# Another order of the stages inside a turn, and identity products placed anew

### Which function is being tuned?

```python
h = tok(x, W, b)                          # patches of 16 frames, stride 8, product with W
h = h + attn0(layernorm(h), ...)          # 2 gated products, scores, softmax, values, 2 gates
h = h + peer(layernorm(h), ...)           # queries (8 heads x 2 halves of 32), l2 norm,
                                          #   top 16 of 64 keys per half, top 16 of the pairs,
                                          #   gelu(h . down[i]) * softmax weight * up[i]
h = h + attn1(layernorm(h) + positions, Wq, bq, Wk, bk, Wv, bv)
h = h + moe(layernorm(h), ...)            # top 4 of 16 experts (128-512-128) and 2 shared ones
```

### What does the change do?

No operation of the reference changes, and neither does the length of a turn. The numbers of the stages change on all four engines, and with them the order in which an engine meets the stages of three groups. `X_IN` is the place in SyncE's list at which a group's input is asked for; it moves from 3 to 4, with the first use at 21 instead of 27. `FILL` goes from 338 products at 72 ticks to 467 at 85 ticks. The numbers of expert items (`ROUTED_AT`, paces, `DOWN_LAG`) stay, those of the shared ones start 9 ticks later.

```diff
@@ -68,62 +68,62 @@
 
 
 S = 496
-X_IN = 3
-SETUP_PE = 261
+X_IN = 4
+SETUP_PE = 286
 SETUP_ACT = 324
-SETUP_DVE = 312
-HALVE = 778
-SHARED_AT = 95
+SETUP_DVE = 346
+HALVE = 649
+SHARED_AT = 104
 ROUTED_AT = 218
 S_PACE = 10
 R_PACE = [21, 21, 12, 13, 8]
-GELU_LAG = 1
+GELU_LAG = 4
 DOWN_LAG = 21
 EVAC_LAG = 1
-TURN_LEAD = 29
-X_LEAD = 23
-W_LEAD = 11
+TURN_LEAD = 22
+X_LEAD = 22
+W_LEAD = 14
 SCATTER_START = 171
 SCATTER_PACE = 1
-FETCH_LAG = 100
+FETCH_LAG = 109
 FETCH_PACE = 9
-ADD_LAG = 12
-FILL = [(26, 19), (28, 2), (32, 2), (79, 15), (113, 2), (114, 2), (120, 8), ...]
+ADD_LAG = 5
+FILL = [(20, 21), (21, 2), (31, 2), (46, 1), (110, 14), (112, 2), (119, 2), ...]
 PE_AT = dict(
-    patch0=27, patch1=29, product=33, ln_in_a0=41, ln_back_a0=80, gated00=114, gated01=115, gated10=121,
-    gated11=130, score_row=154, values_a=165, scores_a=174, turn_probs_a=211, att_a=214, gate0=227, gate1=230,
-    ln_in_a1=260, ln_back_a1=281, queries0=289, turn_queries0=333, squares0=340, keys00=351, inputs0=354,
-    keys01=356, queries1=363, inputs1=370, inputs2=379, turn_queries1=385, inputs3=388, squares1=401, keys10=412,
-    keys11=425, inputs4=426, queries2=427, inputs5=484, inputs6=487, turn_queries2=488, inputs7=505, squares2=505,
-    keys20=514, keys21=523, cells0=551, slots0=559, sums0=614, cells1=640, slots1=671, sums1=725, cells2=752,
-    slots2=765, sums2=817, up=829, ln_in_b0=853, ln_back_b0=873, project0=878, project1=890, scores_b=920,
-    values_b=941, turn_probs_b=969, att_b=980, ln_in_b1=983, ln_back_b1=1001, logits=1011, count=1030, ranks=1045,
-    pick=1051, turn_comb=1107)
+    patch0=21, patch1=22, product=32, ln_in_a0=47, ln_back_a0=111, gated00=113, gated01=120, gated10=134,
+    gated11=135, score_row=156, values_a=165, scores_a=172, turn_probs_a=195, att_a=206, gate0=219, gate1=224,
+    ln_in_a1=260, ln_back_a1=292, queries0=294, turn_queries0=328, squares0=339, keys00=349, inputs0=350,
+    keys01=355, queries1=365, inputs1=376, inputs2=385, turn_queries1=386, squares1=406, keys10=422, inputs3=425,
+    keys11=428, queries2=438, inputs4=445, inputs5=477, inputs6=483, turn_queries2=486, inputs7=490, squares2=501,
+    keys20=514, keys21=518, cells0=547, slots0=562, sums0=622, cells1=663, slots1=673, sums1=721, cells2=755,
+    slots2=764, sums2=808, up=831, ln_in_b0=853, ln_back_b0=878, project0=881, project1=893, scores_b=921,
+    values_b=941, turn_probs_b=970, att_b=975, ln_in_b1=979, ln_back_b1=1009, logits=1010, count=1032, ranks=1041,
+    pick=1057, turn_comb=1104)
 ACT_AT = dict(
-    pieces0=10, pieces1=15, embedded=33, norm_a0=77, normed_a0=89, gated00=90, gated01=104, gated10=111,
-    gated11=134, score_inputs=141, score_row=149, values_a=161, exps_a=181, prob_turned_a=201, attended=206,
-    gate0=209, gate1=233, norm_a1=257, normed_a1=277, query_squares0=301, turned_queries0=333, half_squares0=335,
-    key_scores00=336, key_scores01=349, inputs0=355, query_squares1=356, inputs1=360, inputs2=370,
-    turned_queries1=387, half_squares1=392, inputs3=395, key_scores10=405, key_scores11=415, query_squares2=428,
-    key_indices0=432, inputs4=448, inputs5=478, inputs6=486, turned_queries2=488, half_squares2=497, inputs7=499,
-    cell_exps0=502, key_scores20=503, key_indices1=505, key_scores21=520, cell_exps1=537, cells_turned0=543,
-    cells_turned1=655, key_indices2=686, cell_exps2=703, cells_turned2=746, add_experts=833, norm_b0=854,
-    normed_b0=864, projected0=874, projected1=896, exps_b=913, values_b=940, prob_turned_b=971, add_attended=975,
-    norm_b1=986, normed_b1=996, gate_exps0=1003, gate_exps1=1030, comb_turned=1102)
+    pieces0=10, pieces1=19, embedded=37, norm_a0=93, normed_a0=100, gated00=105, gated01=117, gated10=119,
+    gated11=138, score_inputs=150, score_row=151, values_a=170, exps_a=178, prob_turned_a=187, attended=200,
+    gate0=216, gate1=231, norm_a1=280, normed_a1=282, query_squares0=298, turned_queries0=331, half_squares0=344,
+    key_scores00=353, key_scores01=354, inputs0=360, query_squares1=361, inputs1=374, turned_queries1=379,
+    inputs2=402, half_squares1=405, key_scores10=411, inputs3=424, key_scores11=427, key_indices0=430,
+    query_squares2=444, inputs4=461, inputs5=479, inputs6=481, turned_queries2=490, inputs7=492, half_squares2=498,
+    cell_exps0=501, key_scores20=503, key_indices1=510, key_scores21=519, cell_exps1=528, cells_turned0=543,
+    cells_turned1=669, key_indices2=675, cell_exps2=705, cells_turned2=747, add_experts=845, norm_b0=860,
+    normed_b0=874, projected0=885, projected1=901, exps_b=928, values_b=937, prob_turned_b=970, add_attended=976,
+    norm_b1=993, normed_b1=995, gate_exps0=1003, gate_exps1=1022, comb_turned=1104)
 DVE_AT = dict(
-    stats_a0=58, gated0=135, gated1=162, shift_a=210, sum_a=222, combine=256, stats_a1=263, query_sum0=283,
-    query_scale0=372, first_keys0=385, query_sum1=389, first_indices0=390, query_scale1=395, drop_keys0=402,
-    next_keys0=413, next_indices0=416, first_keys1=431, first_indices1=461, query_sum2=463, drop_keys1=469,
-    query_scale2=480, first_pairs0=488, next_keys1=497, next_indices1=498, next_pairs0=514, weigh0=523,
-    first_pairs1=551, next_pairs1=566, hot0=626, weigh1=639, first_keys2=641, own_blocks0=653, first_indices2=661,
-    drop_keys2=662, next_keys2=677, next_indices2=716, hot1=723, first_pairs2=729, next_pairs2=733, weigh2=739,
-    own_blocks1=751, hot2=769, own_blocks2=871, stats_b0=873, shift_b=912, sum_b=929, stats_b1=991,
-    shift_logits=1015, gate_probs=1022, picks=1038, tile_counts=1047, gates=1054, places=1055, weight_rows=1065,
-    pair_weights=1119)
+    stats_a0=98, gated0=146, gated1=159, shift_a=181, sum_a=224, combine=305, stats_a1=312, query_sum0=322,
+    query_scale0=383, first_keys0=413, query_sum1=416, first_indices0=418, query_scale1=430, drop_keys0=434,
+    next_keys0=435, next_indices0=444, first_keys1=472, first_indices1=475, query_sum2=476, drop_keys1=479,
+    query_scale2=479, first_pairs0=479, next_keys1=500, next_indices1=511, next_pairs0=522, weigh0=537,
+    first_pairs1=562, next_pairs1=611, hot0=629, weigh1=642, first_keys2=643, own_blocks0=645, first_indices2=665,
+    drop_keys2=667, next_keys2=676, next_indices2=709, hot1=720, first_pairs2=724, next_pairs2=751, weigh2=762,
+    own_blocks1=766, hot2=817, own_blocks2=889, stats_b0=902, shift_b=953, sum_b=968, stats_b1=995,
+    shift_logits=1022, gate_probs=1034, picks=1055, tile_counts=1064, gates=1075, places=1091, pair_weights=1113,
+    weight_rows=1116)
 POOL_AT = dict(
-    ln_a0=153, probs_a=216, ln_a1=283, query_norm0=323, half_norms0=395, query_norm1=408, half_norms1=456,
-    mask0=457, candidates0=485, query_norm2=515, candidates1=548, mask1=548, weights0=574, half_norms2=606,
-    weights1=680, candidates2=728, weights2=758, ln_b0=894, probs_b=964, ln_b1=1027)
+    ln_a0=101, probs_a=210, ln_a1=282, query_norm0=317, query_norm1=411, half_norms0=420, half_norms1=468,
+    candidates0=472, query_norm2=493, mask0=506, mask1=533, candidates1=534, weights0=569, half_norms2=583,
+    weights1=682, candidates2=719, weights2=760, ln_b0=894, probs_b=976, ln_b1=1020)
 
 
 def due(at, tick):
```

More of the change, by code:

```diff
@@ L79 @@
 R_PACE = [21, 21, 12, 13, 8]
-GELU_LAG = 1
+GELU_LAG = 4
 DOWN_LAG = 21
 EVAC_LAG = 1
-TURN_LEAD = 29
-X_LEAD = 23
-W_LEAD = 11
+TURN_LEAD = 22
+X_LEAD = 22
+W_LEAD = 14
 SCATTER_START = 171
 SCATTER_PACE = 1
-FETCH_LAG = 100
+FETCH_LAG = 109
 FETCH_PACE = 9
-ADD_LAG = 12
-FILL = [(26, 19), (28, 2), (32, 2), (79, 15), (113, 2), (114, 2), (120, 8), (129, 2), (153, 8), (164, 2), (173, 3), (210, 12), (213, 2), (226, 2), (229, 2), (259, 9), (362, 3), (378, 2), (384, 8), (400, 2), (424, 3), (483, 5), (486, 2), (487, 9), (504, 2), (522, 1), (524, 2), (528, 2), (536, 2), (558, 4), (609, 2), (610, 2), (613, 14), (625, 2), (639, 3), (660, 2), (669, 3), (706, 17), (709, 2), (722, 2), (724, 1), (751, 10), (755, 1), (776, 9), (828, 6), (880, 3), (968, 5), (979, 2), (983, 4), (1000, 13), (1024, 2), (1032, 2), (1054, 4), (1071, 3), (1106, 2), (1107, 2), (1202, 8), (1205, 2), (1218, 2), (1220, 5), (1247, 10), (1272, 9), (1324, 6), (1376, 3), (1464, 6), (1475, 2), (1479, 4), (1496, 13), (1520, 2), (1540, 5), (1546, 2), (1602, 2)]
+ADD_LAG = 5
@@ new lines @@
```

(1 more changed line is left out.)

### What does the profiler show before the change?

How to read it: one execution, slowest core, us unless ns; L and a number is a source line. 1 busy time by engine, 2 the same in 40 slices (tenths; PEclk the granted TensorE clock), 3 DMA queues, 4 the chain that set the end, 5 groups by cost and what they waited for, 6 DMA issues and landing times.

```text
span 1318.9 us, 26246 instructions
## 1 busy us (share of the span) xinstructions
PE 1121.2 (85%) x8199; PEld 912.3 (69%) x8199; DVE 925.1 (70%) x5871; ACT 656.2 (50%) x1656; POOL 736.4 (56%) x927
## 2 busy tenths in 40 slices
PE   6877788898887997989887988898988999996982
PEld 5645665676566776777766776777767788986882
DVE  1259969995999499949998599858894599623001
ACT  1233215432534476637644566556544675664561
POOL 1036125412576565247778773347787887667753
PEclk9979989898987999999799989998988989998997
DMA  3600000000002343234224433244146555765792
GB/s 102 192 1 13 1 1 1 13 1 1 2 20 92 123 133 88 73 113 124 81 82 123 130 115 97 67 134 115 55 122 194 168 178 164 240 213 180 248 299 86
DMA packets 96660, 138.00 MB, mean 105 GB/s; under 512 B 9285, under 2 KB 71176, under 8 KB 96520
## 3 DMA queue, kind: packets, MB, share of 16 engines
q0 software_dynamic: 30336, 100.85, 24.1%
q1 hardware_dynamic: 66184, 35.47, 9.5%
HBM read 112.76 MB, written 23.53 MB: 103 GB/s over the span
## 4 chain that ended last, share of the span: by engine, by line
DVE 43%; PE 27%; POOL 13%; issue 7%; ACT 5%; DMA 3%; SPq 0%; POOLq 0%; DVEq 0%; ACTq 0%
PE bank L581 25%; DVE idx L1648 4%; POOL gbuf L1156 4%; DVE hot L1698 4%; DVE sc L1636 4%; DVE idx L1630 4%; POOL wbuf L1180 3%; DVE cand L1660 2%; PE bank L585 2%; DVE top L1642 2%; DMA wbuf<-in_c_experts_dram,wrow 2%; DVE hot L1705 2%; POOL xs_dram L1170 2%; DVE cand L1669 2%; DVE hot L1702 2%
## 5 line engine op out<-in xcount | busy, mean ns | idle before, releaser
L1421 ACT ACTIVATE hid<-bank,wbuf 128x128 f32<-128x128 f32 x672 | 192.3, 379 | 77.5 <-PE bank L581 77.1
L1180 POOL DMA_INDIRECT wbuf<-in_c_experts_dram,wrow x168 | 170.0, 1012 | 60.9 <-issue 32.4
L581 PE MATMUL bank<-xTs,wbuf 128*128 128x128 f32 x1344 | 196.1, 293 | 9.0 <-DMA wbuf<-in_c_experts_dram,wrow 8.9
L581 PEld LDWEIGHTS bank<-xTs,wbuf 128*128 128x128 f32 x1344 | 177.7, 205 | 23.5 <-issue 17.4
L581 PE MATMUL bank<-wbuf,hid 128*128 128x128 f32 x1344 | 188.5, 286 | 6.2 <-ACT ybuf L1433 4.5
L581 PEld LDWEIGHTS bank<-wbuf,hid 128*128 128x128 f32 x1344 | 173.2, 201 | 12.0 <-ACT hid L1421 5.8
L1170 POOL DMA_INDIRECT xs_dram<-xtok,slot x96 | 101.5, 1057 | 35.4 <-issue 27.1
L1156 POOL DMA_INDIRECT gbuf<-ys_dram,slot x96 | 95.7, 997 | 39.9 <-issue 38.6
L1570 DVE BATCH_NORM_STATS2 bn<-bank 128x6 f32<-128x128 f32 (+1 forms) x96 | 22.2, 286 | 134.8 <-PE bank L585 134.4
L581 PEld LDWEIGHTS bank<-ident 128*128 128x128 f32 x676 | 92.3, 209 | 10.6 <-issue 4.0
L1828 DVE SCALAR_TENSOR_TENSOR otile<-gbuf,wk,otile 128x128 f32<-128x128 f32 (+1 forms) x96 | 33.5, 404 | 93.8 <-DMA gbuf<-ys_dram,slot 93.2
(11 more groups left out here) (268 smaller groups left out, 2650.8 us busy)
## 6 DMA issues: line engine op xcount, KB each, us to landing
xbuf<-xs_dram SPq DMA_DIRECT2D x39, 256.0 KB, 4.5
ys_dram<-ybuf SPq DMA_DIRECT2D x39, 256.0 KB, 3.2
xs_dram<-gbuf SPq DMA_DIRECT2D x2, 2432.0 KB, 15.8
xin<-in_x_dram SPq DMA_DIRECT2D x8, 372.0 KB
wbuf<-in_c_experts_dram,wrow POOLq DMA_INDIRECT x168, 4.9
xs_dram<-xtok,slot POOLq DMA_INDIRECT x96
gbuf<-ys_dram,slot POOLq DMA_INDIRECT x96, 3.2
w<-in_L_ffn_se_w_dram SPq DMA_DIRECT2D x2, 512.0 KB
```

Of the source, the lines that this page charges most:

```text
L581: return pe.matmul(o, lhsT, rhs, start=start, stop=stop)
L1180: pool.indirect_dma_start(wbuf[:, r % RING, :], None, a["c_experts"], bass.IndirectOffsetOnAxis(wrow[:, bl % 2, t:t + 1], 0)).then_inc(w_i ...
L1421: ins = ae.activation(hid[:, k % 3, f, :], UP[k % 2][:, 128 * f:128 * f + 128], ACT.Gelu, bias=bias)
```

### What were the times without the change?

| | before |
|---|---|
| median of 3 runs | 1320.13 us |
| the profiled execution, its span | 1320.72 us, 1318.9 us |
| TensorE products busy | 1121.2 us (85%), 8199 instructions |
| VectorE busy | 925.1 us (70%) |
| ScalarE busy | 656.2 us (50%) |
| GpSimd busy | 736.4 us (56%) |
| granted TensorE clock, mean | 0.922 |
| chain that ended last: VectorE, TensorE, GpSimd, ScalarE, transfers | 43%, 27%, 13%, 5%, 3% |

### Faster or slower?

New time over old: 0.9886, so faster.

The changed kernel took 1304.27 us (median of 8 runs, 1300.48 to 1318.19) against 1319.78 us for the kernel before (8 runs, 1315.21 to 1325.53); the ratio is 0.9886, with a 95% interval from 0.9853 to 0.9918. The forecast was 1310 us.

The account below looks back on a forecast made before the run. No single engine is full where the change acts, so time was taken as VectorE's work plus its stalls. Sum: 1320 - 14 (order) + 8 (products) - 4 (clock) = 1310 us, range 1288 to 1334 us.

Parts of the forecast that it names:

- 14 us gained by the order: VectorE's list with routing stages ahead, and GpSimd's mask moved: 1 us a turn each, 14 us over seven turns.
- The largest stall would stay: VectorE's wait before the layer norm statistics, 134.4 us in all, about 17 us per group, hardly touched by the change.
- The masking out of the way: GpSimd's 3.3 us mask no longer precedes the attention probabilities and third query norm VectorE waits for: 1 us a turn gained.
- The first layer's statistics behind two routing stages: In VectorE's list, the first layer's statistics stand behind two routing stages: 1 us a turn gained.
- The products: 129 further TensorE identity products, nearly all in first three turns: 8 us lost; clock up some 0.04, about 4 us back.
- The bound of 38 us: Most TensorE time the further identity products could cost: 129 x 294 ns = 38 us, 8 us counted on the path.
- The tail and the input: The tail keeps its item order, and the input is still asked for ahead of first use: 0 us each.

### Why was the prediction right, and where steps missed?

The change places the stages of three overlapping groups in another order on all four engines, moves some lags, and places the identity products anew (467 for 338). The forecast was 1310 us, from 14 us gained by the order, 8 us lost and 4 us given back by the products. The measured time is 1304.27 us against 1319.78 us, ratio 0.9886, inside its range.

**The main cause.** The new order of the stages. With no identity products on either side, the new order with its lags is 1.7% faster than the old (ratios of 0.9992 and 1.0165 to the kernel before, 22 us; 25 us by the medians). The largest single move found in it is GpSimd's first masking of the expert inputs. It stood where VectorE scales the maxima of the second attention, and that scaling, 0.17 us of work, lasted until the 3.3 us masking ended: 2.5 us long in three turns, 1.25 in two, 10.7 us over eight groups against 2.2 after the change. With this one stage moved in the kernel before, the time fell from 1323.52 to 1313.74 us (ratio 0.9922 [0.9875, 0.9970]); with it put back in the changed kernel it took 1318.11 us, 0.8% more than the changed kernel. Without products on either side it gains 0.6%. So it carries 0.6 to 0.8%. The rest of the order with its lags carries 1.1% when no products are there; which moves do was not settled. In the traces VectorE waits 17 us less for the query norms and the squares in front of them. The lags alone are not it: under the old order they cost 1.4%.

**The largest stall would stay.** Right. VectorE's wait for the second layer's first statistics was 11.60 us in the turn looked at, before and after, and its wait for all layer norm statistics together 134.4 and 134.5 us: the three stages around it keep their order on VectorE and on TensorE.

**The masking out of the way, 1 us a turn.** The stage was the right one and its effect had the right sign, but the path was wrong. The reason given was that the masking delays the attention probabilities and the third query norm, which VectorE then waits for. With the masking alone moved, VectorE's wait for query norms did not fall (20.5 us before, 21.7 after) and its idle time fell by 1.8 us; its busy time fell by 8.8 us. The two engines got in each other's way inside one instruction. A wait of this kind is in no list of waits, since the engine counts as busy; it shows only as a 92 x 4 scaling that takes 2.5 us. Its size was 8 to 11 us over all turns, against the 7 us of the sum, so that this term came near is luck.

**The first layer's statistics behind two routing stages, 1 us a turn.** The move was not tested by itself, but the wait that it was to save was not there. In the kernel before, VectorE waited 0.0 us in front of these statistics in each of groups 1 to 7; the 134.4 us stand at the start of the first group and in front of the other statistics. In the changed kernel it waited 0.9 us there in all. The move was also by one stage and not two, as the statistics stood behind the first of them already.

**The products: 8 us lost, 4 us given back.** This term missed in size and in kind. Of a cost on the path hardly anything is to be seen: the first group's work starts 1.2 us later on TensorE, behind 42 instead of 38 such instructions, and in the turn from 59.1 to 176.1 us TensorE is busy 96.2 us instead of 88.8 and the turn is as long as before (117.0 and 117.1 us). The bound of 38 us behind it counted one instruction of 294 ns for each of 129 products; each has two, which overlap, and they made TensorE busy 30.3 us longer. The clock rose by 0.09 and 0.10 in the second and third turn after the first group, not by 0.04, and in the first hardly (0.87 to 0.88). And the products' worth is not in their number: with 338 of them in the new places the ratio is 0.9901 [0.9875, 0.9928], with 467 it is 0.9886 [0.9853, 0.9918]. It is in their places: the old 338 in the new order gave a ratio of 0.9988, no better than none (0.9992), although they raised the mean clock from 0.87 to about 0.915. There 28, 38 and 20 of their instructions stood in front of the gates' product of the first three groups, which was ready, and held it up by 10.9 us in all; in the new places nothing of that is left. In the old order the old list was worth 1.6%; in the new order the new list is worth 1.1%. So the list had to be placed anew for the order's gain to come out on top of it. Nor is the new list any good in the old order: under the old tables, with the new lags, it took 1.0512 of the time of the kernel before (1390.54 us), and the old tables with the new lags and no products at all took 1.0305 (with the input's place and four smaller numbers as before).

**The tail and the input, 0 us each.** The tail is right: the last 329 us are 329.3 and 329.6 us long. The input's new place was not tested by itself.

That the sum came within 6 us of the result is in part luck, as its two halves erred apart. The order was worth 22 us without products, not 14. The products took back 7 us, the difference between the 1.6% that the old list was worth in its order and the 1.1% of the new one in its own, and not the 4 us of the sum. Neither half came from the paths that were named.

### What carries over to other kernels?

In a kernel whose engines run side by side, look for instructions whose mean is far above their shortest, not only for waits: a small VectorE operation from SBUF to SBUF that takes microseconds may be standing behind a long GpSimd instruction, as the scaling of 0.17 us did that took 2.51, and moving one stage can take it away (9.8 us here, for one number). Identity products that hold the TensorE clock up (fillers) belong to one order of the stages: what stood in front of a wait stands in front of ready work in another, and the mean clock does not show it. When the order changes, measure both orders without fillers first, then place them anew, and look in the timeline for what starts right behind each batch. Parts of a schedule that were made together cannot be judged by putting one back: the old tables under the new lags and list took 1.05 of the time before, and the new lags alone, without products, 1.03 against 1.0165 with the old ones.

### What did the runs show of the hardware?

- VectorE's 92 x 4 float32 scaling, SBUF to SBUF, took 0.17 us by itself, and during a GpSimd product of 128 x 1472 float32 (3.3 us) it lasted until that ended: 2.51 us, to 613.06 us against 613.04, and with the masking put back in the changed kernel 3.29 us, to 612.90 us against 612.88. A VectorE reduction that reads PSUM ran inside such a product at its usual 0.52 us.
- The granted clock can rise with no gain in time: from 0.75 to 0.89 over the stretch from 100 to 430 us, with VectorE's work in it at 283.17 and 283.22 us. In the order that the list was made for, the same list brought the clock from 0.72 to the same 0.89, and the work from 276.47 to 291.34 us.
